# Second attention: last key scores before the first weighted values, last exponentials before the inverse, the maxima's row at the step's end

## The diff under test

In the second attention alone (layer 1), TensorE's order in a step was: first rows, first weighted values, second rows, key scores of pairs 6 and 7, maxima to rows, second weighted values. It becomes: first rows, key scores of pairs 6 and 7, first weighted values, second rows, second weighted values, maxima to rows. On ScalarE the inverse of the first denominators moves from in front of the exponentials of pairs 6 and 7 to behind them. The order in the first attention stays.

```diff
@@ ScalarE, attend(layer)
-                    if layer == 1:
-                        invert(n, 0)
                     exponentials(n, (6, 7))
-                    if layer == 0:
-                        invert(n, 0)
+                    invert(n, 0)
@@ TensorE, attend(layer)
+                    if layer == 1:
+                        key_scores(n, (6, 7))
                     weigh_values(n, 0)
-                    if m < hi and layer == 1:
+                    if layer == 0:
+                        key_scores(n, (6, 7))
+                    elif m < hi:
                         second_rows(m)
-                    key_scores(n, (6, 7))
...
-                    if m < hi:
+                    if m < hi and layer == 0:
                         maxima_to_rows(m)
                     if n == 0:
                         pe.wait_ge(v_raw, 4)
                     weigh_values(n, 1)
+                    if m < hi and layer == 1:
+                        maxima_to_rows(m)
```

## What the kernel has to compute

```
scores = einsum('bhqd,bhkd->bhqk', rope(Q), rope(K))
p = softmax(where(mask, neg, scores));  p = where(mask, 0, p)
out = einsum('bhqk,bhkd->bhqd', p, V)
x = x + tanh(g_xattn[1]) * (out @ Wo.T + bo)
```

## The kernel as it stood

| | before |
|---|---|
| median of 3 runs | 763.3 us (761.43 to 763.53) |
| the profiled execution | 764.37 us, its span 762.6 us |
| busy TensorE, VectorE, ScalarE, GpSimd | 88%, 60%, 46%, 30% of the span |
| mean granted TensorE clock | 0.968 |
| chain that ended last | PE 70%, DVE 13%, issue 8%, ACT 3% |

### Its profile

One profiled execution on the slowest core, in us unless ns is written; L12 is line 12 of the kernel. 1 busy time (PEld: TensorE's weight loads), 2 busy tenths in 40 slices (PEclk: granted clock), 3 DMA queues, 4 the chain that ended last, 5 costly groups with the idle time before them and its releaser, 6 DMA issues.

```text
span 762.6 us, 13653 instructions
## 1 busy us (share of the span) xinstructions
PE 670.9 (88%) x5072; PEld 542.0 (71%) x5072; DVE 456.3 (60%) x919; ACT 348.5 (46%) x776; POOL 226.6 (30%) x213
## 2 busy tenths in 40 slices
PE   5799988989997867874898987999988999999998
PEld 4567765768885545552555544999976899999997
DVE  3767754511106566768688655456897877777713
ACT  2456564656663232132555645323247555566400
POOL 5744411400000230035756221000134454445500
PEclk9999997999999998997999999999999999999999
DMA  6955761391000033205767740400000566655313
GB/s 237 276 154 149 208 177 37 125 425 44 0 0 2 2 141 127 51 1 125 131 130 144 127 99 5 163 1 1 1 1 1 180 210 220 218 208 198 119 28 110
DMA packets 61349, 87.20 MB, mean 114 GB/s; under 512 B 17256, under 2 KB 50664, under 8 KB 60264
## 3 DMA queue, kind: packets, MB, share of 16 engines
q1 hardware_dynamic: 60496, 85.90, 38.0%
q10 hardware_dynamic: 800, 0.59, 0.3%
HBM read 63.54 MB, written 18.73 MB: 108 GB/s over the span
## 4 chain that ended last, share of the span: by engine, by line
PE 70%; DVE 13%; issue 8%; ACT 3%; DMA 3%; POOL 3%; ACTq 0%; SPq 0%; DVEq 0%; POOLq 0%
PE ps L1036 68%; DVE keep L1951 2%; DMA keep<-in_x 1%; DVE mcol L1766 1%; PE ps L1042 1%; DVE keep L1962 1%; DMA att<-in_wd 1%; DVE keep L1959 1%; DVE keep L1944 1%; DVE G L2163 1%; DVE mcol L1768 1%; ACT vp L744 1%; ACT big L744 1%; DVE hhi_s L2090 1%; POOL tlo L674 1%
## 5 line engine op out<-in xcount | busy, mean ns | idle before, releaser
L1036 PE MATMUL ps<-thi,whi 128*128 128x256 f32 x256 | 73.6, 288 | 4.9 <-POOL tlo L674 2.1
L1036 PE MATMUL ps<-keep 128*128 128x120 bf16 (+7 forms) x473 | 59.7, 256 | 20.4 <-DVE keep L1951 15.3
L1036 PE MATMUL ps<-thi,wlo 128*128 128x256 f32 x256 | 72.4, 283 | 0.0
L1036 PE MATMUL ps<-tlo,whi 128*128 128x256 f32 x256 | 72.4, 283 | 0.0
L840 ACT ACTIVATE ps<-ps 128x256 f32<-128x256 f32 x128 | 47.6, 372 | 38.5 <-PE ps L1036 38.5
L1036 PEld LDWEIGHTS ps<-keep 128*128 128x128 bf16 (+1 forms) x473 | 34.6, 113 | 40.7 <-DVE keep L1951 26.3
L946 ACT ACTIVATE att<-ps 128x512 f32<-128x512 f32 x48 | 28.6, 596 | 67.5 <-PE ps L1036 67.4
L545 POOL TENSOR_TENSOR kbr<-khi,keep 128x616 fp32r<-128x616 f32 x32 | 39.9, 1270 | 63.9 <-PE ps L1036 60.4
L1036 PEld LDWEIGHTS ps<-thi,whi 128*128 128x128 f32 x256 | 49.0, 191 | 6.8 <-issue 4.7
L1036 PE MATMUL ps<-xhi,phi 128*128 128x512 f32 x128 | 50.7, 396 | 2.8 <-ACT ps L840 2.8
L744 ACT ACTIVATE big<-ps 77x512 f32<-77x512 f32 x64 | 34.5, 588 | 36.5 <-PE ps L1036 35.9
(11 more groups left out here) (236 smaller groups left out, 1856.4 us busy)
## 6 DMA issues: line engine op xcount, KB each, us to landing
q_rows<-qhi SPq DMA_DIRECT2D x32, 256.0 KB, 3.0
big<-in_piw SPq DMA_DIRECT2D x4, 2048.0 KB, 12.4
qpair<-q_rows SPq DMA_DIRECT2D x8, 768.0 KB, 5.6
qhead<-q_rows SPq DMA_DIRECT2D x8, 768.0 KB, 8.1
q_rows<-qlo SPq DMA_DIRECT2D x16, 256.0 KB, 2.9
att<-in_wg SPq DMA_DIRECT2D x8, 512.0 KB, 3.7
att<-in_wu SPq DMA_DIRECT2D x8, 512.0 KB, 4.7
att<-in_wd SPq DMA_DIRECT2D x8, 512.0 KB, 5.5
```

Source lines behind the costliest of these rows:

```text
L1036: return pe.matmul(out, lhsT, rhs, start=start, stop=stop, skip_group_check=True)
```

## A guess before measuring

No engine was full: a chain through TensorE and VectorE's second maxima bounded the second attention's steps. Six steps at 0.7 us (4.2) plus two at 1.2 us (2.4) gave 6.6 us, hence 756.7 us, range 753.5 to 760.8 us.

## On the chip

Change in run time: -1.3%.

| | before | after |
|---|---|---|
| median, first comparison | 763.07 us (4 executions) | 753.14 us (4, 750.83 to 756.92) |
| ratio | | 0.9869, 95% interval 0.9823 to 0.9914 |
| the profiled execution, its span | 764.37, 762.6 us | 756.92, 755.1 us |
| mean granted TensorE clock | 0.968 | 0.968 |
| busy TensorE, VectorE, ScalarE, GpSimd | 88, 60, 46, 30% | 89, 61, 46, 30% |

The account below looks back on a forecast made before the run.

Parts of the forecast that it names:

- these exponentials for the last two steps alone: Last two steps: the last exponentials run under the first weighted values, so step seven's 1.94 us wait goes.
- the net gain of a step with second rows: Six of eight second-attention steps: second weighted values cover the 1.3 us maxima wait, less 0.6 us; net 0.7 us each.
- a price of 0.6 us on ScalarE: Between weighted values' end and inverse: the maxima row's copy, 0.37 us, plus about 0.25 us for the transposition before it.
- 1.3 was taken for all: TensorE's waits for the second maxima: 8.9 us in seven cases, the same 1.3 us each.
- The last two steps: Steps without second rows: 1.94 us of wait goes, 0.74 us of key scores comes out; net 1.2 us, twice 2.4 us.
- The end of the attention: Behind the eight steps: no cost entered; what follows the attention starts earlier by the whole 6.6 us.
- the later divide: VectorE, before the second maxima: first weighted values end 0.74 us later, yet maxima still end about when the weighted values do.
- The rival built on it, 763.5 us: Later divide delays maxima past the weighted values; row's copy holds inverse and exponentials over 1 us per step; within 0.3%: 0.09.

Follow-up runs that it names:

- a second comparison: The changed kernel again without edit, beside the kernel before: 755.5 us, ratio 0.9881 (0.9832 to 0.993).

## Looking back

### Why the prediction was right in its mechanism and too small in its size

Main cause. In six of the eight steps of the second attention TensorE stood idle for 1.1 to 1.3 us, 7.3 us in all, until VectorE had the second maxima. The new order puts the second weighted values, 1.9 us of work, over that time, and the last key scores so early that their exponentials are ready for them. A full step fell from 13.7 (13.5 in the last two of the six) to 12.56 us with the same 12.3 us of TensorE work and the same granted clock of 1.00. With the new order in these six steps alone the kernel took 756.47 us, against 762.71 before and 755.5 with the whole change.

Neither part does it alone. With only the maxima's transposition moved to the end of the step the kernel took 762.04 us (ratio 0.9951 to 1.0032): the second weighted values then waited 0.93 us for the exponentials of pairs 6 and 7. With only the last key scores, their exponentials and the inverse moved it took 772.95 us: nothing was left to put over the maxima, the wait grew to 1.6 us, and the granted clock was 0.80 over a step. By estimate the half clock cost up to 3.4 of the step's 16.9 us, which leaves 13.5, so this part alone was worth at most 0.2 of the 1.1 us. The Trainium skill, "PSUM — Partial Sum Buffer", section "Engine vs sequencer instructions", has matmuls start and complete in program order. The traces agree: in the kernel before, the exponentials for the second weighted values ended at 416.50 us, yet the weighted values began at 417.15, behind the transposition that waited for the maxima until 416.93. For most of the 1.3 us they were not ready themselves, so the last key scores had to move too. The prediction counts on these exponentials for the last two steps alone and does not say that the six steps need them early.

Direction, mechanism and both places, the six steps and the last two, were forecast rightly. The forecast of 756.7 us, 6.6 us of gain, was too small against 753.14 us, which lies 0.4 us below its range. Point by point:

- The term that was mis-sized is the net gain of a step with second rows, put at 0.7 us (1.3 us of wait less a price of 0.6 us on ScalarE), six times, 4.2 us. From the first step's beginning to the sixth step's second weighted values the traces differ by 6.78 us (1.42 in the first, 5.36 in the next five). The price of the sixth step, 0.44 us, falls behind that mark (from these weighted values to the next step's scores of pairs 2 and 3 it is 3.46 us before, 3.90 after). Counted as the forecast counts, the six steps gave 6.34 us, 1.06 each.
- What was gained at the wait was more than the wait. From the last key scores to the work behind the transposition it is 417.15 - 414.88 = 2.27 us before, and to the work behind the scores 394.02 - 393.35 = 0.67 after: 1.60 us, of which the wait was 1.31. The transposition, 0.22 us, also left this place, yet the forecast only charged it at its new one, and so counted it as new work. On the other hand three of the six waits were 1.12 or 1.13 us, and 1.3 was taken for all.
- The price in front of the inverse was put at 0.6 us and measured 0.45. Before, the inverse began 0.14 us after TensorE had gone on from the second weighted values (405.32, 405.46), now 0.62 us (386.56, 387.18), and the first exponential 0.97 us before and 1.42 after. The inverse began before the row's copy, beside it, had ended by the records.
- The last two steps were put at 2.4 us, and the traces differ by 2.37 from the sixth step's second weighted values to the eighth's. That these agree is in part luck: the 2.37 hold the 0.44 us of the sixth step's price, so the two steps gave 2.81. The idle time that went was 1.39 and 1.38 us, and not 1.2: the forecast counted from the inverse (453.38) and took all 0.74 us of the last key scores off, though these had begun at 453.25. Against this the last step now waited 0.9 us for the maxima's row, which left at 437.50 and was back at 447.36 us. It cost 0.5 us net, since the wait for exponentials behind it fell from 0.90 to 0.45 us.
- The end of the attention was put at nothing. There the divide stood on VectorE behind the splitting of the shared weights and began at 460.91 us though its inverse was there at 460.19: with that, 0.70 us were given back.
- That the later divide would not push the maxima beyond the weighted values, by estimate, held: they ended at 398.88 us, the weighted values at 399.13. Counted from the first rows, the first weighted values began 0.48 us later than before (not 0.74), and the maxima ended 0.30 us later. The rival built on it, 763.5 us, did not come.
- Together the trace's gain in the attention is 6.34 + 2.81 - 0.70 = 8.45 us. The 9.9 us of the medians are not shown to be more: a second comparison gave 7.2 us, and the interval of the first is 6.6 to 13.5. How the rest of the program lay against the clock moved the two profiled executions by 2.5 and 3.4 us in opposite directions, and no part of the forecast could know it.

### What to carry to other kernels

Where an engine waits for a result, look for work of the same step that is ready and at least as long as the wait, and check that this work is itself not waiting for something that the reordering brings too close: two moves may be worth nothing or cost time one by one, and gain 1.1 us per step together, so test them together before giving either up. When an instruction moves, book it at both places, off the old and onto the new. A result that is handed on later in the step eats the slack of the transfer behind it, so look at the last use of that transfer, where no further step hides it.

### What the runs showed of the hardware

With the last key scores, their exponentials and the inverse moved and the transposition left in place, a wait of 1.60 us in one piece in each step came with a granted clock of 0.79 to 0.80 over four steps one after the other, and 0.89 over the one ahead of them, where 1.3 us in nearly the same place left it at 1.00. TensorE's records there show the same matmuls at up to 1.93 us for 16 instead of 1.07. The kernel took 10.2 us longer (8.5 by the ratio of 1.0111), some five times what the longer wait comes to (six times 0.3 us). The Trainium skill, "TensorE: Matmul & The Clock Gate", section "HAM oscillation — how this bites in real kernels", tells of a loop whose wait, longer than the one here, brings the slow clock back in each round. The trace agrees in the pattern, with its 0.80 in step after step, not in the length of the wait. That the longer wait alone did it is not shown: these steps also had their busy stretches in another order.

Where the half clock falls differs from execution to execution of one kernel: the two traces of the changed kernel have a granted clock of 0.91 and 1.00 between 120 and 140 us, and the kernel before, whose program is the same there, 0.83. Executions of before spread from 758.14 to 770.68 us. What a change of 8 us is made of is read from the steps of the traces.
